# Layer 0 of a compressed interaction network: one fp32 matmul per tile replaced by three fp32r passes, with the splitting work spread over ScalarE and VectorE

### Which function is being tuned?

```python
def reference(dense_ctx, ids, tbl_0, ..., W_top1, b_top1, W_top2, b_top2, W_top3, w0, b0, w1, b1, w2, b2):
    e = jnp.stack([tbl_0[ids[:, 0]], ..., tbl_38[ids[:, 38]]], axis=1)     # 1024 x 39 x 16
    x0 = xk = e
    for w, b in ((w0, b0), (w1, b1), (w2, b2)):                            # each w is (39, fk, 128)
        out = jnp.einsum('bid,bjd,ijs->bsd', x0, xk, w) + b[None, :, None]
        outs.append(out); xk = out
    z = jnp.sum(jnp.concatenate(outs[1:], axis=1), axis=-1)                # layers 1 and 2, summed over d
    h = jnp.concatenate([z, dense_ctx], axis=1)
    h = jnp.maximum(h @ W_top1 + b_top1, 0.0)
    h = jnp.maximum(h @ W_top2 + b_top2, 0.0)
    return h @ W_top3
```

### What does the change do?

From the third quad on, layer 0 works on split numbers: ScalarE rounds each product tile to fp32r (`high`), VectorE subtracts it from the product (`low`), and TensorE runs three fp32r passes per tile (`w0h` with `high`, `w0l` with `high`, `w0h` with `low`). The first two quads keep the fp32 matmul. VectorE now scales groups 3, 6 and 9 instead of 4 and 9, adding them onto leaves of groups 0, 5 and 8; the leaves go from 32 to 28, and VectorE's additions per block from five steps to four. The second accumulating DMA waits for VectorE's group 6 and ScalarE's group 7 (ScalarE's group 6 before), and the first addition step waits for both DMAs (the third step waited for the second one before). Of the quad after the next, VectorE makes product tiles 0 to 5 in blocks 1 to 3 and tile 6 in block 0 of the next quad; before, it made tiles 0 and 1 in block 3 and tiles 2 to 6 in blocks 0 and 1 of the next quad. `w0` and `w0t` lie in the buffer of `g`, which is not written until they have been used, and `b1` has a tile of its own.

```diff
-DVE_GROUPS = (4, 9)
-ACT_GROUPS = (0, 1, 2, 3, 5, 6, 7, 8)
+DVE_GROUPS = (3, 6, 9)
+ACT_GROUPS = (0, 1, 2, 4, 5, 7, 8)
 BANKS = 5
-RING = BANKS - 1
 NA, ND = len(ACT_GROUPS), len(DVE_GROUPS)
...
-LEAVES = 32
-STEPS = 5
-ONTO = {4: 2, 9: 7}
+LEAVES = 28
+STEPS = 4
+ONTO = {3: 0, 6: 5, 9: 8}
...
+ROUND_AT = {23: (2, 0), 26: (2, 1), 33: (2, 2), 36: (2, 3), 3: (1, 4), 6: (1, 5), 13: (1, 6)}
...
-        w0 = sb("w0", [ROWS, TILES, S])
-        w0t = sb("w0t", [ROWS, TILES, S])
+        w0h = sb("w0h", [ROWS, TILES, S], F32R)
+        w0l = sb("w0l", [ROWS, TILES, S], F32R)
+        high = sb("high", [ROWS, TILES, QPOINTS], F32R)
+        low = sb("low", [ROWS, LOWS, QPOINTS], F32R)
...
+        raw = g[0:ROWS, :, :].rearrange("p i b -> p (i b)")
+        w0 = raw[:, F * S:(F + TILES) * S].rearrange("p (t s) -> p t s", s=S)
+        w0t = raw[:, (F + TILES) * S:(F + 2 * TILES) * S].rearrange("p (t s) -> p t s", s=S)
...
             def add_low(q, c):
 
                 b = q * QBLOCKS + c
-                pool.wait_ge(act_scaled, b * NA + ACT_GROUPS.index(3) + 1 + RING)
-                pool.wait_ge(dve_scaled, b * ND + 1 + 1)
+                pool.wait_ge(act_scaled, (b + 1) * NA + ACT_GROUPS.index(4) + 1)
+                pool.wait_ge(dve_scaled, (b + 1) * ND + DVE_GROUPS.index(3) + 1)
                 pool.sem_inc(additions_begun, 1)
                 pool.dma_start(m[:, c % 2, 0:8, :], m[:, c % 2, 8:16, :], accum_op=ALU.add).then_inc(low_added[c], 16)
 
             def add_mid(q, c):
 
                 b = q * QBLOCKS + c
-                pool.wait_ge(act_scaled, b * NA + ACT_GROUPS.index(6) + 1 + RING)
+                pool.wait_ge(act_scaled, (b + 1) * NA + ACT_GROUPS.index(7) + 1)
+                pool.wait_ge(dve_scaled, (b + 1) * ND + DVE_GROUPS.index(6) + 1)
                 pool.sem_inc(additions_begun, 1)
-                pool.dma_start(m[:, c % 2, 16:20, :], m[:, c % 2, 20:24, :], accum_op=ALU.add).then_inc(mid_added[c], 16)
+                pool.dma_start(m[:, c % 2, 20:24, :], m[:, c % 2, 16:20, :], accum_op=ALU.add).then_inc(mid_added[c], 16)
...
-                pe.wait_ge(pairs_ready, q * TILES + tile + 1)
-                pe.matmul(pv[:, :], w0[:, tile, :], pairs[0:ROWS, tile, :], start=(tile == 0),
-                          stop=(tile == TILES - 1)).then_inc(pairs_used, 1)
+                start, stop = tile == 0, tile == TILES - 1
+                if isinstance(q, int) and q < 2:
+                    pe.wait_ge(products_made, q * TILES + tile + 1)
+                    pe.matmul(pv[:, :], w0[:, tile, :], pairs[0:ROWS, tile, :], start=start, stop=stop).then_inc(pairs_used, 1)
+                    return
+                if isinstance(q, int) and q == 2 and tile == 0:
+                    pe.wait_ge(w0h_ready, 1)
+                    pe.wait_ge(w0l_ready, 1)
+                pe.wait_ge(high_made, (q - 2) * TILES + tile + 1)
+                pe.matmul(pv[:, :], w0h[:, tile, :], high[:, tile, :], start=start, stop=False)
+                pe.matmul(pv[:, :], w0l[:, tile, :], high[:, tile, :], start=False, stop=False)
+                pe.wait_ge(low_made, (q - 2) * TILES + tile + 1)
+                pe.matmul(pv[:, :], w0h[:, tile, :], low[:, tile % LOWS, :], start=False,
+                          stop=stop).then_inc(pairs_used, 1)
...
-                if n in DVE_GROUPS:
-                    pe.wait_ge(dve_scaled, b * ND + DVE_GROUPS.index(n) + 1)
+                occupant, since = (n - BANKS, b + 1) if n >= BANKS else (n + GROUPS - BANKS, b)
+                if occupant in DVE_GROUPS:
+                    pe.wait_ge(dve_scaled, since * ND + DVE_GROUPS.index(occupant) + 1)
                 else:
-                    pe.wait_ge(act_scaled, b * NA + ACT_GROUPS.index(n) + 1)
+                    pe.wait_ge(act_scaled, since * NA + ACT_GROUPS.index(occupant) + 1)
...
+            def round_product(q, tile):
+
+                act.wait_ge(products_made, q * TILES + tile + 1)
+                nc.scalar.activation(high[:, tile, :], pairs[0:ROWS, tile, :], ACT.Copy).then_inc(high_made, 1)
...
+                    if at in ROUND_AT:
+                        ahead, tile = ROUND_AT[at]
+                        if ahead == 2 and far or ahead == 1 and not last and n > 0:
+                            round_product(q + ahead, tile)
...
+            def low_part(q, tile):
+
+                dve.wait_ge(high_made, (q - 2) * TILES + tile + 1)
+                past, user = (q, tile - LOWS) if tile >= LOWS else (q - 1, tile + LOWS if tile + LOWS < TILES else tile)
+                dve.wait_ge(pairs_used, past * TILES + user + 1)
+                nc.vector.tensor_tensor(low[:, tile % LOWS, :], pairs[0:ROWS, tile, :],
+                                        high[:, tile, :].bitcast(F32), ALU.subtract).then_inc(low_made, 1)
...
-                dve.wait_ge(act_scaled, b * NA + ACT_GROUPS.index(ONTO[n]) + 1 + RING)
+                dve.wait_ge(act_scaled, (b + 1) * NA + ACT_GROUPS.index(ONTO[n]) + 1)
                 dve.wait_ge(t_ready, b * GROUPS + n + 1)
-                for k, (i, onto) in enumerate(zip(FIELDS[n], FIELDS[ONTO[n]])):
-                    mm = m[:, c % 2, leaf(onto), :]
-                    ins = nc.vector.scalar_tensor_tensor(mm, pt[:, n % BANKS, k * S:(k + 1) * S], x[:, par, c, i:i + 1], mm,
-                                                         ALU.mult, ALU.add)
+                for k, i in enumerate(FIELDS[n]):
+                    mm = m[:, c % 2, leaf(ONTO[n], k), :]
+                    onto = mm if k < len(FIELDS[ONTO[n]]) else b1[:]
+                    ins = nc.vector.scalar_tensor_tensor(mm, pt[:, n % BANKS, k * S:(k + 1) * S], x[:, par, c, i:i + 1],
+                                                         onto, ALU.mult, ALU.add)
                 ins.then_inc(dve_scaled, 1)
...
                 if step == 0:
                     dve.wait_ge(low_added[c], (q + 1) * 16)
-                    dve.wait_ge(act_scaled, (b + 1) * NA + RING)
-                    dve.wait_ge(dve_scaled, (b + 1) * ND + 1)
+                    dve.wait_ge(mid_added[c], (q + 1) * 16)
+                    dve.wait_ge(act_scaled, (b + 2) * NA)
+                    dve.wait_ge(dve_scaled, (b + 2) * ND)
                 else:
                     dve.wait_ge(summed, (b + 2) * STEPS + step)
-                n, other = ((8, 24), (4, 4), (4, 16), (2, 2), (1, 1))[step]
-                if step == 2:
-                    dve.wait_ge(mid_added[c], (q + 1) * 16)
+                n, other = ((8, 20), (4, 4), (2, 2), (1, 1))[step]
...
                 for c in range(QBLOCKS):
                     before = (q, c - 1) if c else (q - 1, QBLOCKS - 1)
-                    if c < 2 and ahead > 0:
-                        product(q + 1, 1 - par, 2 * c + 2)
-                        product(q + 1, 1 - par, 2 * c + 3)
-                    if c == 1 and ahead > 0:
+                    if n == 0 and c == 0:
+                        product(q + 1, 1 - par, 2)
+                    if n == 0 and c == 1:
                         product(q + 1, 1 - par, 6)
-                    if c == 2:
-                        diagonal(q, par, n == 0)
-                    if c == 3 and ahead > 1:
-                        product(q + 2, par, 0)
-                    scale(q, par, c, 4)
+                    scale(q, par, c, 3)
+                    if n == 0 and c == 0:
+                        product(q + 1, 1 - par, 3)
                     if c == 3 and ahead > 0:
                         split_v(q + 1, 1 - par)
                     if c > 0 or n > 0:
                         for step in range(STEPS):
                             add(*before, step, n == 0 or (n == 1 and c == 0))
-                    if c == 3 and ahead > 1:
+                    scale(q, par, c, 6)
+                    if c == 0 and n == 0:
+                        product(q + 1, 1 - par, 4)
+                    if c < 2 and ahead > 0 and n > 0:
+                        low_part(q + 1, 4 + 2 * c)
+                    if c == 0 and ahead > 0 and n > 0:
+                        product(q + 1, 1 - par, 6)
+                    if c == 1 and ahead > 1:
+                        product(q + 2, par, 0)
+                    if c > 1 and ahead > 1:
+                        low_part(q + 2, 2 * c - 4)
+                        product(q + 2, par, 2 * c - 2)
+                    scale(q, par, c, 9)
+                    if c == 0 and n == 0:
+                        product(q + 1, 1 - par, 5)
+                    if c == 0 and ahead > 0 and n > 0:
+                        low_part(q + 1, 5)
+                    if c == 1 and ahead > 1:
                         product(q + 2, par, 1)
-                    scale(q, par, c, 9)
-
-            dve.wait_ge(consts_in, 16 * 6)
+                    if c == 1:
+                        diagonal(q, par, n == 0)
+                    if c > 1 and ahead > 1:
+                        low_part(q + 2, 2 * c - 3)
+                        product(q + 2, par, 2 * c - 1)
+
```

(61 more changed lines are left out.)

### What did one profiled run look like?

One profiled execution on the slowest core, in us unless ns is written; L12 is line 12 of the kernel. 1 busy time (PEld: TensorE's weight loads), 2 busy tenths in 40 slices (PEclk: granted clock), 3 DMA queues, 4 the chain that ended last, 5 costly groups with the idle time before them and its releaser, 6 DMA issues.

```text
span 1325.6 us, 23656 instructions
## 1 busy us (share of the span) xinstructions
PE 1279.3 (97%) x5072; PEld 935.2 (71%) x5072; DVE 908.4 (69%) x1957; ACT 1146.4 (86%) x4186; POOL 658.8 (50%) x642
## 2 busy tenths in 40 slices
PE   0899999999999999999999999999999999999998
PEld 0577777777777777777787777777777777777553
DVE  2388777777657777877846787777746787787600
ACT  1599999999869999999959999999968999999712
POOL 7756555556535556555534655555634555322100
PEclk9999999999999999999999999999999999999889
DMA  6786777677637767667646766767745776765400
GB/s 177 187 188 142 147 151 160 146 152 151 137 76 156 158 144 155 144 148 157 146 88 134 153 146 151 154 140 155 150 97 123 159 147 147 155 124 121 82 0 0
DMA packets 97083, 180.56 MB, mean 136 GB/s; under 512 B 16955, under 2 KB 30032, under 8 KB 97020
## 3 DMA queue, kind: packets, MB, share of 16 engines
q0 software_dynamic: 48128, 103.38, 45.3%
q1 hardware_dynamic: 46504, 72.91, 17.3%
q10 hardware_dynamic: 2388, 3.60, 1.0%
HBM read 74.00 MB, written 5.12 MB: 60 GB/s over the span
## 4 chain that ended last, share of the span: by engine, by line
PE 91%; ACT 3%; DVE 2%; DMA 1%; POOL 1%; issue 1%; SPq 0%; DVEq 0%; ACTq 0%
PE pt L358 21%; PE pt L360 21%; PE pt L359 21%; PE pv L342 14%; PE px L379 5%; PE pg L368 5%; ACT m L504 2%; DVE m L636 1%; PE px L334 1%; PE pt L455 1%; PE pt L391 1%; PE pt L393 1%; POOL looked L272 1%; DMA m<-m 1%; PE pt L392 1%
## 5 line engine op out<-in xcount | busy, mean ns | idle before, releaser
L504 ACT ACTIVATE m<-pt,x 128x128 f32<-128x128 f32 x3968 | 1080.3, 430 | 80.2 <-PE pt L360 56.3
L358 PE MATMUL pt<-w1h,vh 128*128 128x512 f32 (+1 forms) x1280 | 630.0, 492 | 3.0 <-DVE vl L603 1.8
L360 PE MATMUL pt<-w1h,vl 128*128 128x512 f32 (+1 forms) x1280 | 499.6, 390 | 0.0
L359 PE MATMUL pt<-w1l,vh 128*128 128x512 f32 (+1 forms) x1280 | 499.1, 390 | 0.0
L614 DVE SCALAR_TENSOR_TENSOR m<-pt,x,m 128x128 f32<-128x128 f32 x1024 | 288.1, 344 | 286.4 <-PE pt L360 260.8
L272 POOL DMA_INDIRECT looked<-tables_dram,idx_now x330 | 381.7, 1157 | 124.8 <-issue 108.4
L636 DVE TENSOR_TENSOR m<-m 128x512 f32<-128x512 f32 (+2 forms) x512 | 389.8, 761 | 16.3 <-DMA m<-m 3.2
L291 POOL DMA_DIRECT2D m<-m x128 | 124.2, 970 | 408.0 <-DVE m L614 311.2
L358 PEld LDWEIGHTS pt<-w1h,vh 128*128 128x128 f32 x1280 | 241.2, 188 | 109.7 <-issue 52.5
L359 PEld LDWEIGHTS pt<-w1l,vh 128*128 128x128 f32 x1280 | 242.3, 189 | 97.1 <-issue 50.3
L360 PEld LDWEIGHTS pt<-w1h,vl 128*128 128x128 f32 x1280 | 240.9, 188 | 51.6
(11 more groups left out here) (40 smaller groups left out, 218.1 us busy)
## 6 DMA issues: line engine op xcount, KB each, us to landing
m<-m POOLq DMA_DIRECT2D x128, 512.0 KB, 5.2
pairs<-xt_dram SPq DMA_DIRECT2D x224, 234.0 KB
m<-m POOLq DMA_DIRECT2D x128, 256.0 KB, 4.9
fields<-xt_dram SPq DMA_DIRECT2D x32, 234.0 KB
looked<-tables_dram,idx_now POOLq DMA_INDIRECT x330, 4.1
xt_dram<-looked SPq DMA_DIRECT2D x64, 53.6 KB
xrow<-xt_dram SPq DMA_DIRECT2D x32, 78.0 KB
xt_dram<-looked SPq DMA_DIRECT2D x32, 48.8 KB
```

The source lines that it names most:

```text
L358: pe.matmul(out, vh[:, par, pts], w1h[:, cols], start=True, stop=False)
L359: pe.matmul(out, vh[:, par, pts], w1l[:, cols], start=False, stop=False)
L360: pe.matmul(out, vl[:, par, pts], w1h[:, cols], start=False, stop=True).then_inc(t_ready, 1)
L504: ins = nc.scalar.activation(m[:, c % 2, leaf(i), :], pt[:, n % BANKS, k * S:(k + 1) * S], ACT.Copy, scale=x[:, par, c, i:i + 1])
```

### How fast was the old version?

| what | value |
|---|---|
| time, median of 3 runs | 1324.05 us (1323.3 to 1329.49) |
| profiled execution | 1327.41 us, span 1325.6 us |
| TensorE matmuls busy | 1279.3 us, 97% |
| ScalarE busy | 1146.4 us, 86% |
| VectorE busy | 908.4 us, 69% |
| chain of waits, TensorE's share | 91% |
| 600 to 640 us: TensorE, ScalarE, VectorE busy | 40.00, 38.95, 30.43 us |
| the same 40 us: granted clock, DMA share | 1.00, 0.71 |
| accumulating DMAs, issue to landing, median | 5.2 us (512 KB), 4.9 us (256 KB) |

### What was expected?

TensorE was taken to stay the limit: 33 us saved on layer 0 gives 1291 us, and 21 us of new waits makes 1312 us, range 1291 to 1340.

### Did it help?

Run time went up by 3.9%.

The changed kernel takes 1377.63 us (median, 1375.22 to 1378.86) beside 1325.31 us of the kernel before: a ratio of 1.0389, 95% interval 1.0366 to 1.0411. It is 52 us slower.

A forecast was written before the change was run, and what follows sets the result against it.

The forecast's parts named there:

- The saving on TensorE: Layer 0 tiles on TensorE: three fp32r passes cost 0.70 us instead of 0.86, removing 33 us over 210 tiles.
- The sum: Whole kernel: 33 us off TensorE's path gives 1291 us, plus 21 us of new waits gives 1312 us.
- The work of the other engines: Busy time over the run: ScalarE stays at about 1146 us, VectorE goes from 908 to about 1099 us.
- The term for new waits: Steady quads: engines not keeping step cost 0.7 us for each of 30 quads, 21 us.
- the median landing of 4.9 us: Second accumulating DMA, needed before VectorE's first addition: taken to land 4.9 us after issue.
- Its way to the slower side: VectorE becomes pacer, waiting 0.4 us per block on late accumulation, over 1.5 us per quad: 1338 us; slower had chance 0.28.
- The reason given for the waits: ScalarE and VectorE, both near 95% or above of about 1160 us, won't all keep step with TensorE as in-order engines.

### Why was the prediction wrong?

The prediction said 1312 us (1291 to 1340) and faster as likelier; the kernel took 1377.6 us, 52 us more than before.

The main cause is the regrouping of layer 1, not the split of layer 0. With the new groups, VectorE's first addition of a block waits for the second accumulating DMA, and this DMA lands late once in every quad. With that wait alone taken away (the DMA kept, but adding onto a spare tile, so that the leaves of group 5 are left out of the sum) the kernel took 1335.9 us instead of 1377.6: 42 of the 52 us. With the regrouping alone, layer 0 left in fp32, it took 1409 us.

What held:

- **The saving on TensorE.** The sum had 0.86 us for an fp32 tile and 0.70 for three fp32r passes. The trace shows 0.70, and the slots with a layer 0 tile went from 1.56 to 1.39 or 1.40 us, 1.1 us per quad. The Trainium skill ("FP8 and Floating Point Precision", TensorE Precision Notes) says that true fp32 is four passes through the array. The trace is near that: an fp32 tile took the time of 3.7 fp32r passes (0.86 over 0.233), and the change replaces it by three.
- **The work of the other engines.** Forecast were 1146 us of ScalarE and 1099 of VectorE; busy were 1136 and 1073.

What failed:

- **The term for new waits.** The sum took 0.7 us per quad, 21 us in all. Measured are 3.0 us per quad, in which TensorE stands at group 1 of three blocks for the bank that VectorE's group 6 held. That is more than the 1.1 us per quad saved on layer 0, so the mean quad, away from layer 2 and from both ends, went from 36.05 to 38.00 us. The prediction named the mechanism, a late accumulation before the first addition, but had for it only the median landing of 4.9 us. Its way to the slower side, 0.4 us per block or 1.5 us per quad, was near what this wait turned out to be worth (1.7 us per quad came back without it), and still gave only 1338 us; the order and the first quad, below, stood in neither sum. The median hid the case that counts: in block 0 the DMA is in flight beside the next loads (share 0.98) and lands after 5.9 to 7.0 us, in block 1 after 3.2 to 3.5 us. That the loads delay it is argued from the traces. The addition that needs it comes 4.6 us or less after the issue in the other blocks and has to stand some 1.8 us in this one. Before, the same DMA landed as late (6.3 to 7.4 us), but the addition that needed it came 8.7 us after the issue.
- **The reason given for the waits.** The prediction argued from totals: VectorE and ScalarE at 95% of the span would not keep step. The 95% set the busy time of the whole run against a span without its start, end and layer 2, and so came out too high; and the totals do not set the time. Without VectorE's 210 subtractions (118 us less busy; the third pass reads the rounded product again) the kernel took 1378.0 us, the same. With both the subtractions and the DMA wait gone it took 1333.5, against 1335.9 with the DMA wait alone gone.
- **Where TensorE's saving went.** Behind the DMA wait lies a second limit, which is an order and not an amount. In the last block of a quad VectorE scales group 3, splits `v`, adds the block before together and scales group 6: 5.5 us. TensorE gets from the end of group 3 to the bank of group 6, seven groups on, in 4.7 us. It stands 1.2 us there, about what layer 0 saves per quad. So without the DMA wait a quad takes 36.3 us, beside 36.05 before the change. That the amount of work is not this limit is shown by the run without the DMA wait and the subtractions, in which 1.17 us of it stayed; that the order is, is read from the trace, as no run shortened this stretch with the DMA wait gone. Before, VectorE scaled groups 4 and 9 and did the additions between those, five groups apart instead of three. Moving additions behind the scaling of group 6 gave back only 22 to 26 us (1355.8 us with the DMA wait and the last three of five additions moved there, 1352.0 us with the wait kept, the last three of four additions moved there and products and subtractions behind group 9): the additions then ended later, and ScalarE, which writes over their leaves, waited for them 41 and 69 us. With the DMA wait in place, too, little of the saving reaches the time. The changed kernel is 31.6 us faster than the one with the regrouping alone, near the 33 of the sum, but that is luck: a good part of it is TensorE's granted clock, which was 0.96 in 9 of 18 such quads with the regrouping alone and in one of 18 in the changed kernel. At a clock of 1.00 a quad took 38.35 us with the regrouping alone and 37.88 us with the split, 0.5 us less.
- **The start.** The first quad takes 51.9 us instead of 41.0, which the sum did not have. The trace shows VectorE waiting there for an accumulating DMA (4.2 us, before the change 2.6) and for the loads of products now made earlier (3.0 us), and TensorE after it. The second DMA is not what makes it long: without the wait for it the first quad took 53.3 us, and 52.6 with the subtractions gone too, and VectorE then stood 7.4 and 6.7 us for the same loads. This first quad is what keeps the kernel without the DMA wait behind the kernel before: its next 30 quads took 1135.1 us beside 1132.6. No run put the products back by themselves, so that their loads are the cause is argued from the traces, not shown.

The sizes close roughly: 33 us saved on TensorE, 42 us lost to the DMA wait, some 1.2 us per quad (35 us) to the order, 11 us in the first quad, less 4 us at the start and in the last quad, make +51 us, beside the 52 measured.

### What carries over to other kernels?

For work on an in-order engine that frees buffers of a ring, count the chain between two of its releases against the slots until the buffer is wanted; its busy share says nothing about it. Take for a DMA's landing the one at the place where its data is needed, beside the transfers in flight there, and not the median of all. When work moves earlier in an engine's order, ask who waited for what it pushes back. Before a difference of two runs is put down to an edit, compare the granted clock of their stretches.

### What did the runs show of the hardware?

The same accumulating DMA of 256 KB landed in 3.3 us after one issue and in 6.2 us after another 11 us earlier, the second beside the loads of `xrow`, `fields` and `pairs` that SyncE had issued from 606 us on.

TensorE's granted clock in the changed kernel fell around a pause at the start. Group 2 of the first block began 10.4 us after group 1 (6.8 us in the kernel before), and in the stretch from 50.6 to 53.5 us the clock was 0.50, the 1.2 GHz level, with groups 1.28 us apart instead of 0.70; from 59 to 66 us it was 1.00 again, the 2.4 GHz level. The third row, again near the 1.2 GHz level, is from the quad with the longest delay in the steady part, behind a wait of 1.82 us at group 1. The clock is third from the right:

```profile
50.60:53.50 2.90, 2.90 (x9) 2.25 (x8) 0.60 (x3) 1.14 (x4) 2.29 (x3) 0.50 0.85 243
59.00:66.00 7.00, 7.00 (x28) 5.04 (x27) 3.45 (x10) 5.91 (x22) 4.86 (x5) 1.00 1.07 234
767.00:770.50 3.50, 3.50 (x10) 2.70 (x9) 2.46 (x7) 2.17 (x9) 1.80 (x3) 0.52 0.55 110
```

In the other 17 plain quads (those away from layer 2 and from both ends), whose delays at group 1 of block 0 average 1.3 us, the clock stayed at 1.00. With the regrouping alone these delays average 2.0 us where the clock stayed at 1.00, and in 9 of the 18 plain quads it fell, to 0.51 from 499.0 to 502.5 us (the 1.2 GHz level) behind a wait of 2.31 us. Such a quad took 40.33 us beside 38.35; 0.3 us of the difference is the delay itself, 2.3 us there beside 2.0.
